# Self attentions of a two-layer decoder: another order of TensorE's work in a step

## What was changed

TensorE's step now begins with the scores. Their bias has been added at the end of the previous step, by halves of the four banks, each half as soon as VectorE has used that half of the scores. The turn of the result moves between the two halves of the transposes. The weighted values alternate between the two entries of the pair (the two halves of the output rows) instead of doing all heads of one entry first, and wait for the copied halves one by one. ScalarE copies the turned result between its two copies of transposed weights.

```diff
@@ -350,6 +350,16 @@
 
             def step(t, u, i):
                 v = 1 - u
+                if has(t, 0, PAIRS):
+                    pe.wait_ge(xs_ready, t + 1)
+                    pe.wait_ge(kbd_ready, 2 * t + 2)
+                    for g in range(GROUPS):
+                        strip = slice(32 * g, 32 * g + 32)
+                        for b in range(2):
+                            mm = nc.tensor.matmul(psS[QP * b:QP * (b + 1), g, 0:GC], q_pair[strip, u, b, :],
+                                                  Kbd[strip, u, b, :], start=False, stop=True, skip_group_check=True)
+                        if g % 2 == 1:
+                            mm.then_inc(s_ready, 1)
                 if has(t, 1, PAIRS + 1):
 
                     for half in range(2):
@@ -360,42 +370,29 @@
                             mm = nc.tensor.transpose(psT[0:PT, half, hp * 128:(hp + 1) * 128], P[:, v, at:at + PT],
                                                      core.ident[:])
                         mm.then_inc(t_ready, 1)
-                if has(t, 2, PAIRS + 2):
-                    pe.wait_ge(o_moved, t - 1)
-                    pe.wait_ge(vbd_ready, min(t + 1, PAIRS) if isinstance(t, int) else t + 1)
-                    wait_pos(pe, ot_moved, t - 2)
-                    nc.tensor.transpose(psOT[:, 0:128], O[:, u, :], core.ident[:]).then_inc(ot_ready, 1)
-                if has(t, 0, PAIRS):
-                    pe.wait_ge(xs_ready, t + 1)
-                    pe.wait_ge(kbd_ready, 2 * t + 2)
-                    wait_pos(pe, s_used, 2 * t)
-                    for g in range(GROUPS):
-                        for part in range(PARTS):
-                            nc.tensor.matmul(psS[:, g, 0:GC], ident_bf16[:],
-                                             bias_parts[:, part, :].unsqueeze(1).to_broadcast([128, HG, S]),
-                                             start=(part == 0), stop=False, skip_group_check=True)
-                    for g in range(GROUPS):
-                        strip = slice(32 * g, 32 * g + 32)
-                        for b in range(2):
-                            mm = nc.tensor.matmul(psS[QP * b:QP * (b + 1), g, 0:GC], q_pair[strip, u, b, :],
-                                                  Kbd[strip, u, b, :], start=False, stop=True, skip_group_check=True)
-                        if g % 2 == 1:
-                            mm.then_inc(s_ready, 1)
+                        if half == 0 and has(t, 2, PAIRS + 1):
+                            turn_result(t, u)
+                if isinstance(t, int) and t == PAIRS + 1:
+                    turn_result(t, u)
+                if has(t, -1, PAIRS - 1):
+                    make_bias(t, 0)
                 if has(t, 2, PAIRS + 2):
                     pe.wait_ge(ot_moved, t - 1)
                     nc.tensor.matmul(psY[0:PT, 0:128], OT[:, u, :], W["wo"][:], start=True, stop=True).then_inc(y_ready, 1)
                 if has(t, 1, PAIRS + 1):
 
-                    pe.wait_ge(t_moved, 2 * t)
                     pe.wait_ge(vbd_ready, t)
                     wait_pos(pe, o_moved, t - 1)
-                    for b in range(2):
-                        for hp in range(H // 2):
+                    for hp in range(H // 2):
+                        if hp % 4 == 0:
+                            pe.wait_ge(t_moved, 2 * t - 1 + hp // 4)
+                        for b in range(2):
                             mm = nc.tensor.matmul(
                                 psO[QP * b:QP * (b + 1), hp * 18:(hp + 1) * 18], PTr[:, hp, QP * b:QP * (b + 1)],
                                 Vbd[:, v, b, 2 * hp:2 * hp + 2, :], start=True, stop=True)
                     mm.then_inc(o_ready, 1)
                 if has(t, -1, PAIRS - 1):
+                    make_bias(t, 1)
 
                     pe.wait_ge(xs_ready, t + 2)
                     wait_pos(pe, vbd_ready, t + 1)
@@ -404,6 +401,21 @@
                         mm = nc.tensor.matmul(psV[0:PT, b * 128:(b + 1) * 128], x_twice[:, v, b, :, :], W["wv"][:],
                                               start=True, stop=True)
                     mm.then_inc(v_ready, 1)
+
+            def turn_result(t, u):
+                pe.wait_ge(o_moved, t - 1)
+                pe.wait_ge(vbd_ready, min(t + 1, PAIRS) if isinstance(t, int) else t + 1)
+                wait_pos(pe, ot_moved, t - 2)
+                nc.tensor.transpose(psOT[:, 0:128], O[:, u, :], core.ident[:]).then_inc(ot_ready, 1)
+
+            def make_bias(t, half):
+
+                wait_pos(pe, s_used, 2 * t + 1 + half)
+                for g in (2 * half, 2 * half + 1):
+                    for part in range(PARTS):
+                        nc.tensor.matmul(psS[:, g, 0:GC], ident_bf16[:],
+                                         bias_parts[:, part, :].unsqueeze(1).to_broadcast([128, HG, S]),
+                                         start=(part == 0), stop=False, skip_group_check=True)
 
             in_steps(pe, *steps, step)
 
@@ -481,12 +493,14 @@
 
             def step(t, u, i):
                 v = 1 - u
+                def move_turned(half):
+                    act.wait_ge(t_ready, 2 * t - 1 + half)
+                    wait_pos(act, o_ready, t - 1)
+                    nc.scalar.copy(PTr[:, 4 * half:4 * half + 4, :],
+                                   psT[0:PT, half, :].rearrange("p (h c) -> p h c", c=128)).then_inc(t_moved, 1)
+
                 if has(t, 1, PAIRS + 1):
-                    for half in range(2):
-                        act.wait_ge(t_ready, 2 * t - 1 + half)
-                        wait_pos(act, o_ready, t - 1)
-                        nc.scalar.copy(PTr[:, 4 * half:4 * half + 4, :],
-                                       psT[0:PT, half, :].rearrange("p (h c) -> p h c", c=128)).then_inc(t_moved, 1)
+                    move_turned(0)
                 if has(t, 2, PAIRS + 2):
                     act.wait_ge(ot_ready, t - 1)
                     wait_pos(act, y_ready, t - 2)
@@ -496,6 +510,8 @@
                         nc.scalar.activation(dst, src, ACT.Identity, bias=cols[:, 4:5]).then_inc(ot_moved, 1)
                     else:
                         nc.scalar.copy(dst, src).then_inc(ot_moved, 1)
+                if has(t, 1, PAIRS + 1):
+                    move_turned(1)
                 if has(t, -1, PAIRS - 1):
 
                     wait_pos(act, s_ready, 2 * t)
```

## The computation

```python
# layer 0: 16 heads of 8, rotary positions, causal mask
Q, K, V = x @ Wq.T + bq, x @ Wk.T + bk, x @ Wv.T + bv
Q, K = _rope(Q, pos), _rope(K, pos)
scores = jnp.where(causal, jnp.einsum('bhqd,bhkd->bhqk', Q, K) * scale, NEG_INF)
attn = jnp.einsum('bhqk,bhkd->bhqd', jax.nn.softmax(scores, axis=-1), V)
x = _layernorm(x + concat @ Wo.T + bo)
...
# layer 1: no rotary positions; a bias table in place of the mask
attn = jnp.einsum('bhid,bhjd->bhij', q, k) * scale + phi_bias(L)[None, None]
out = jnp.einsum('bhij,bhjd->bhid', jax.nn.softmax(attn, axis=-1), v)
x = _layernorm(x + out @ w_proj + b_proj)
```

## The kernel as it stood

| what | value |
| --- | --- |
| median of 3 runs | 1571.54 us (1565.39 to 1580.73) |
| profiled execution, its own time | 1557.99 us |
| its span in the profile | 1556.2 us |
| mean granted TensorE clock, whole span | 0.891 |
| busy: PE, DVE, ACT, POOL | 83%, 65%, 53%, 33% |

### One profiled run, no edit

The page is one execution under the profiler, slowest core; times in us unless marked ns, Lnnn a source line. Parts: engine busy times, 40 slices in busy tenths (PEclk is TensorE's granted clock), DMA queues, the critical chain, the costliest instruction groups (busy, mean ns, idle before and its releaser), DMA issues. The chain is left out here.

```text
span 1556.2 us, 44739 instructions
## 1 busy us (share of the span) xinstructions
PE 1289.0 (83%) x17559; PEld 917.6 (59%) x17559; DVE 1018.9 (65%) x2390; ACT 820.5 (53%) x1334; POOL 511.9 (33%) x544
## 2 busy tenths in 40 slices
PE   5986299999999999999998759997896897763695
PEld 2775036666666666666666537775775465442695
DVE  3554278888888888888887256665554454336796
ACT  1443218777777777777776552223443375543122
POOL 3221666666566666665660030001211000003000
PEclk9876559999999999999999859998996799885798
DMA  4000333232333333233220020004600399933300
GB/s 113 2 0 15 106 127 104 98 110 94 97 110 110 110 110 106 94 106 106 87 88 32 2 81 1 1 0 152 173 0 16 98 284 254 261 108 136 84 2 25
DMA packets 57880, 140.12 MB, mean 90 GB/s; under 512 B 21104, under 2 KB 30688, under 8 KB 56832
## 3 DMA queue, kind: packets, MB, share of 16 engines
q1 hardware_dynamic: 57728, 137.88, 29.5%
HBM read 92.65 MB, written 0.95 MB: 60 GB/s over the span
## 5 line engine op out<-in xcount | busy, mean ns | idle before, releaser
L917 DVE TENSOR_REDUCE c_thirds<-c_ring 112x1 f32<-112x500 f32 x768 | 481.3, 671 | 91.6 <-PE c_ring L791 88.5
L1011 ACT ACTIVATE c_P<-c_psE 125x896 f32<-125x896 f32 x384 | 350.9, 919 | 120.2 <-PE c_psE L834 118.1
L791 PE MATMUL c_ring<-c_Kst,c_Qst 64*112 64x500 f16 x768 | 172.8, 395 | 17.9 <-DVE c_thirds L917 12.5
L834 PE MATMUL c_psE<-c_Qst,c_Kst 64*125 64x112 f16 x3072 | 168.6, 229 | 17.6 <-ACT c_P L1011 9.7
L738 POOL TENSOR_TENSOR c_k_hi<-c_keys_f,c_one 128x500 f16<-128x500 f32 x96 | 98.1, 1022 | 218.4 <-ACT c_keys_f L984 191.7
L846 PE MATMUL c_psO<-c_P,c_V 125*32 125x168 f32 x3072 | 168.7, 313 | 0.0
L834 PEld LDWEIGHTS c_psE<-c_Qst,c_Kst 64*125 64x125 f16 x3072 | 118.5, 134 | 75.3 <-ACT c_P L1011 46.9
L709 POOL TENSOR_TENSOR c_ctx_lo<-c_ctx_f,c_ctx_hi 128x500 f16<-128x500 f32 x96 | 109.1, 1137 | 7.5
L741 POOL TENSOR_TENSOR c_k_lo<-c_keys_f,c_k_hi 128x500 f16<-128x500 f32 x96 | 108.9, 1135 | 7.5
L849 PE MATMUL c_psO<-c_P,c_V 125*32 125x56 f32 x3072 | 108.5, 213 | 0.0
L849 PEld LDWEIGHTS c_psO<-c_P,c_V 125*32 125x32 f32 x3072 | 100.1, 110 | 9.9
(11 more groups left out here) (317 smaller groups left out, 2656.5 us busy)
## 6 DMA issues: line engine op xcount, KB each, us to landing
c_ctx_f<-in_ctxT SPq DMA_DIRECT2D x32, 750.0 KB
c_Kst<-c_k_hi SPq DMA_DIRECT2D x64, 375.0 KB
c_ctxT<-in_ctxT SPq DMA_DIRECT2D x32, 750.0 KB, 23.9
c_rows<-in_ctx SPq DMA_DIRECT2D x32, 672.0 KB
c_Kst<-c_k_lo SPq DMA_DIRECT2D x32, 375.0 KB
c_Qst<-c_q_hi SPq DMA_DIRECT2D x64, 56.0 KB
m_spread<-m_flat SPq DMA_DIRECT2D x8, 392.0 KB, 7.6
c_mask<-in_mask SPq DMA_DIRECT2D x32, 82.0 KB
```

The costliest lines, as they stand in the source:

```text
L791: nc.tensor.matmul(ring[k % Units.RING][0:PT, 0:THIRD], Qst[v][strips[half], g, 2 * half:2 * half + 2, :], Kst[v][strips[half], g, THIRD * ...
L834: mm = nc.tensor.matmul(psE[0:CHUNK, units.slot(h, unit), half, PT * g:PT * (g + 1)], Kst[u][rows, g, CHUNK * c:CHUNK * (c + 1)], Qst[u][r ...
L917: nc.vector.tensor_reduce(thirds[:, tile, third:third + 1], ring[k % Units.RING][0:PT, 0:THIRD], AX.X, ALU.max).then_inc(max_read, 1)
L1011: nc.scalar.activation(P[:, c % P_SLOTS, :, :].rearrange("p g (a n) -> p a g n", a=2), psE[0:CHUNK, units.slot(u % 2, ("exp", c)), :, 0:2 ...
```

## A guess before measuring

The prediction took TensorE's stream to bound the self-attention steps. Idle time of 16 us plus alternation of 14 us gave 30 us below 1571.5, hence 1542 us, 8 times in 10 between 1520 and 1563.

## Measured

Faster: a run takes 4.2% less time than it did.

| what | before | after |
| --- | --- | --- |
| median of the fast runs | 1574.84 us (1565.39 to 1580.73, 4 runs) | 1506.09 us (1503.86 to 1515.08, 4 runs) |
| profiled execution, its own time | 1557.99 us | 1515.08 us |
| its span | 1556.2 us | 1513.3 us |
| mean granted clock, whole span | 0.891 | 0.899 |
| first self attention, first scores to the first transpose of the normalization | 113.9 us | 83.5 us |

The ratio is 0.958, with a 95% interval of 0.951 to 0.965: 4.2% faster. The two profiled executions lie 42.9 us apart, and the two stages account for 30.4 + 25.7 = 56.1 us. The other stages took 13 us longer in the profiled execution of after (1312.0 against 1298.8 us).

The account below looks back on a forecast made before the run.

Parts of the forecast that it names:

- the side: Whole kernel: faster by over 1%, chance 0.77; within 1%, 0.19; slower by over 1%, 0.04.
- TensorE's stream bounds these steps: Both self attentions: TensorE, busy 80.86 of 90 and 88.73 of 100 us, sets the step; only idle time and work matter.
- The step of 6.1 us: First self attention: the step length the prediction assumed, about 6.1 us, beside 6.5 us in the second.
- The idle time: Both self attentions: TensorE idles 20.4 us; issuing scores first was counted to save 16 us.
- The wait named: Each self-attention step: value projection waits for VectorE's addition behind the softmax pass, 0.63 us, about 18 us in both.
- VectorE's work: Self-attention steps: VectorE's 4.0 us a step was said to fit beneath TensorE's 5.
- The alternation: Weighted values: alternating output halves takes a pass from 57 to 35 ns, 0.7 us a step, 23 us, counted as 14.
- The discount: Alternation gain: cut from 23 to 14 us for narrower strips and VectorE coming close to the limit.
- the rival: Self attentions: denser TensorE granted less clock, work grows 28 us, alternation brings nothing: 1584 us; slower by over 1%, 0.04.
- The split copy on ScalarE: ScalarE's result copy in the self-attention step: said only to avoid an order problem; no gain counted.
- the bias by halves comes late enough: Self-attention steps: each half's bias must wait for its subtraction, but the next step's scores follow late enough; no cost counted.
- The sum: Both self attentions: 16 us of idle time plus 14 us of alternation, 30 us below 1571.5.

## Looking back

### Why the prediction was wrong on the size, and right on the side

The main cause of the measured outcome: in the old order a step's scores waited, through a loop, for the previous step's softmax pass on VectorE, the addition behind it, the value projection behind that, and then the transposes and the bias. The new order issues the scores first, so that the transposes and the turned result run beside VectorE's pass and no longer behind it; TensorE then stands for only 0.26 us in a step. With it the step at full clock fell from about 5.5 to 4.36 us in layer 0 and from 6.25 to 5.08 us in layer 1, 16 x (1.14 + 1.17) = 37 us. The granted clock rose as well, from 0.82 to 0.91 over the steps of layer 0 and from 0.92 to 0.98 in layer 1, and to 0.99 and 1.00 without the first steps. The two stages together got 56 us shorter, so by difference the clock is put at the other 19 us. Why it rose is not shown.

1. **"TensorE's stream bounds these steps; only its idle time and its work can shorten them."** This step failed. It was read from busy shares of 90% and 89%. With the weighted values alternating and nothing else changed, they fell from 1.83 to 1.11 us, the wait before the value projection grew from 0.69 to 1.41 us, and the kernel took 0.9964 (0.9931 to 0.9998) of the time before. TensorE was busy most of the time and was bound by a loop through VectorE all the same. The step of 6.1 us in the first stage was a misreading too: the steps there took 6.6 us on average, some 5.5 us at full clock and up to 7.35 us with a stretch at half clock.

2. **The idle time, counted as 16 us.** The wait named was the right one, and it is gone. With the new order and the old weighted values the kernel took 0.978 of the time before; the steps at full clock are 5.2 and 5.80 us, which gives 12 us. The wait of 0.69 us was partly replaced by one of 0.26 us for the first half of the bias. VectorE's work was put at 4.0 us a step as its busy share times the step, but that product is 3.5 to 3.8 us; in the new order it is 50.67 us in 60 us, or 3.7 us a step, and it does fit beneath TensorE's 4.1 us.

3. **The alternation, counted as 14 us out of 23.** This term was too small. The rate was right: 35 ns a pass, as read from the context attention. The discount was wrong. Taken on top of the new order it shortens the two stages by 26.5 us, because there the weighted values lie on the path that sets the step, and not beside it: TensorE works without a stop from the first half of the bias through them to the next scores. VectorE, busy for 84% of the steps of layer 0, does not limit the step yet. The Trainium skill, TensorEngine Tiling (Array Packing), Key Properties, says that different tiles can load weights and multiply in parallel; the trace agrees, with 1.11 us in place of 1.83 us. The Trainium skill, TensorE: Matmul & The Clock Gate, LDWEIGHTS, puts a weight load at its columns divided by 1.2 in ns, an estimate of 53 ns for 64 columns; the old order's 57 ns a pass agrees. The 35 ns of the alternating passes lie below that estimate, so there the measurement decides; that the loads of the two column halves overlap is the likely reason, and no run shows it by itself.

4. **The clock, left out of the sum, and in the rival with the wrong sign.** This was the second failure. The rival had a denser TensorE granted less clock. The clock rose instead. In the profiled executions it is 1.00 in the steps of all kernels in the new order but for the first few of a stage, also where TensorE stands 0.69 us in each step and is busy for only 81% of it (1537 us), and it falls in turns in all kernels of the old order, also with the wait cut into 0.21 and 0.31 us (1571 us), with less work (1568 us), or with the bias moved ahead of the transposes (1555 us). With the new order alone the two stages got 29.6 us shorter, of which 12 us are the steps at full clock, so by difference the clock is about 18 us of it.

5. **The split copy on ScalarE "only avoids an order problem", and the bias by halves comes late enough.** The first was not tried by itself. As to the second, the first half does cost a wait of 0.26 us, but with the whole bias moved behind the weighted values the step is about 0.2 us longer in layer 0 and 0.1 us in layer 1, since TensorE then waits 0.39 us for ScalarE's copy: the halves are a small gain.

The sum was 16 + 14 = 30 us. The runs put 12 + 26 + 18 = 56 us in its place, and the medians lie 69 us apart; about 13 us of that is not located in the two stages.

Left open: what in the new order keeps the clock up. It is not the length of the waits, not TensorE's busy share, and not the nearness of the value projection to the transposes by itself. Nor is it that the bias and score matmuls are spread over the step: with the whole bias behind the weighted values the new order has none of them for 3.0 of 4.52 us and kept the full clock, and with the bias ahead of the transposes the old order has none for 3.4 of 5.45 us, a smaller share, and lost it in turns. Each kernel has one profiled execution. Over the whole span the executions of the new order had a clock of 0.893 to 0.906 and those of before 0.879 to 0.892, so the profiled ones are no exception.

### What to carry to other kernels

A busy share near 90% doesn't say that an engine's stream bounds a step: follow the step around its loop, and ask whether work taken away would turn into waiting. Alternating alone was worth 0.4% and the new order alone 2.2%, both together 4.2%: less work for an engine counts only where that work lies on the path that sets the step. Where small matmuls fill half of the array's columns, as the 32 passes here, try alternating between the halves.

### What the runs showed of the hardware

The same 32 passes of 112x64 weights with 18 moving columns took 1.83 us with sixteen passes in a row on the same column half, and 1.11 us when the half changed after every matmul of the program, which is two passes.

The granted clock did not follow the busy share. It was 1.00 over 66 us with TensorE busy for 53.73 us (81%), in the new order with a wait of 0.69 us added, and 0.82 over 90 us with 80.86 us (90%), in the kernel before. The timeline of TensorE in the kernel before shows that it did not follow the wait ahead either: with the old order two neighbouring steps of the kernel before had the same work and the same wait of 0.69 us ahead of the value projection; the projection then took 0.66 us at 47.54 us and 1.16 us at 52.99 us, and the granted clock was 1.00 around the first (47.5 to 48 us) and 0.50 around the second (53 to 54 us), that is 2.4 and 1.2 GHz:

```profile
47.54 0.66 PE L404 MATMUL s_psW<-s_wv,s_x_twice 128*112 128x128 f32 x4 [0.69 <-DVE x L448]
...
52.99 1.16 PE L404 MATMUL s_psW<-s_wv,s_x_twice 128*112 128x128 f32 x4 [0.69 <-DVE x L448]
```

A step of layer 0 that held such a stretch took 6.5 to 7.35 us, others 5.44 to 5.63 us.
